# Copying the attention value sums out of their bank on VectorE instead of ScalarE, with new call orders on all engines

## The diff under test

`keep_yT`, the copy of the value sums from `p_pt` to `yT`, leaves ScalarE's list of calls and enters VectorE's; its waits are the same. The calls of all five engines are put in new orders (the sequence of calls on each engine, none added or dropped, apart from the moved copy). Three waits are added: VectorE's `merge` of part 0 waits for the exponentials of two head pairs before, VectorE's `invert0` for GpSimd's scaling of two heads before, GpSimd's `scale` for `probs` of two heads before.

```diff
@@ VectorE
+            def keep_yT(b, hp, par):
+                dve.wait_ge(y_mm, b * HP + hp + 1)
+                if hp == 0:
+                    wait(dve, out_mm, b - 1)
+                nc.vector.tensor_copy(yT[:, par, hp], p_pt[:, 0:256]).then_inc(yT_made, 1)
+
...
                 dve.wait_ge(later_kept, C + 1)
+                if part == 0:
+                    wait(dve, exp1_made, 2 * (b * HP + hp) - 2)
...
                 dve.wait_ge(exp0_made, G + 1)
+                wait(dve, scaled_made, 2 * G - 2)
...
@@ GpSimd
                 pool.wait_ge(recip0_made, G + 1)
+                wait(pool, probs_made, G - 1)
...
@@ ScalarE
-            def keep_yT(b, hp, par):
-                act.wait_ge(y_mm, b * HP + hp + 1)
-                if hp == 0:
-                    wait(act, out_mm, b - 1)
-                fn(yT[:, par, hp], p_pt[:, 0:256], ACT.Copy).then_inc(yT_made, 1)
...
@@ TensorE, steps (start of one sequence)
                 if not first(b):
-                    mix_values(b - 1, 4, 1 - par, 10)
+                    transpose_probs(b - 1, 10, 5)
                     scores(b - 1, 7, 2)
-                    transpose_probs(b - 1, 10, 5)
-                scores(b, 0, 0)
-                if not first(b):
                     transpose_probs(b - 1, 11, 5)
                     mix_values(b - 1, 5, 1 - par, 12)
-                project_q(b, 2, par)
+                scores(b, 0, 0)
...
@@ ScalarE, steps
                 exps(b, 6, 0)
+                exps(b, 7, 0)
+                keep_later(b, 4, 1)
                 if more:
                     keep_values(b + 1, 1 - par)
...
@@ VectorE, steps
                 merge(b, 4, 2)
+                keep_yT(b, 2, par)
                 weigh1(b, 6, par)
                 combine(b, 6)
...
@@ GpSimd, steps
                 scale(b, 6, par)
+                multiply_k(b, 6)
                 add_rotated(b, 6, 0)
-                multiply_k(b, 6)
                 add_rotated(b, 6, 1)
+                multiply_k(b, 7)
                 scale(b, 7, par)
+                scale(b, 8, par)
+                scale(b, 9, par)
                 add_rotated(b, 7, 0)
...
```

More of the change, by code:

```diff
@@ L300, in steps @@
             def steps(b, par, more, more2):
+                replicate(b, 3, par)
+                place(b, 3, par)
+                place(b, 4, par)
+                place(b, 2, par)
+                replicate(b, 4, par)
+                place(b, 6, par)
+                replicate(b, 5, par)
                 if more2:
                     load_ln(b + 2, par)
[L303 to L308, removed]
+                place(b, 5, par)
                 replicate(b, 6, par)
-                place(b, 5, par)
+                place(b, 7, par)
                 replicate(b, 7, par)
@@ L543, in steps @@
                     transpose_probs(b - 1, 13, 6)
-                    mix_values(b - 1, 6, 1 - par, 14)
-                scores(b, 0, 2)
+                project_q(b, 2, par)
                 if more:
                     positions(b + 1, 1 - par)
+                scores(b, 0, 2)
+                if not first(b):
+                    mix_values(b - 1, 6, 1 - par, 14)
+                project_q(b, 3, par)
                 scores(b, 1, 0)
-                if not first(b):
-                    transpose_probs(b - 1, 14, 7)
-                project_q(b, 3, par)
                 scores(b, 1, 1)
@@ L558, in steps @@
                     codes(b + 1, 1 - par)
+                if not first(b):
+                    transpose_probs(b - 1, 15, 7)
                 scores(b, 2, 0)
+                scores(b, 2, 1)
+                if more:
+                    transpose_positions(b + 1)
+                project_q(b, 4, par)
                 if not first(b):
@@ L562, in steps @@
                 if more:
[L563 to L566, removed]
                     turn(b + 1, 0)
+                scores(b, 2, 2)
                 transpose_probs(b, 0, 0)
-                scores(b, 2, 2)
+                scores(b, 3, 0)
+                transpose_probs(b, 1, 0)
                 project_q(b, 5, par)
-                transpose_probs(b, 1, 0)
-                scores(b, 3, 0)
+                mix_values(b, 0, par, 2)
                 if more:
                     turn(b + 1, 1)
-                mix_values(b, 0, par, 2)
                 scores(b, 3, 1)
@@ L596, in steps @@
                 mix_values(b, 2, par, 6)
+                scores(b, 5, 0)
                 project_q(b, 7, par)
+                if not first(b):
+                    project_out(b - 1, 1 - par, 1, more)
                 transpose_probs(b, 6, 3)
-                scores(b, 5, 0)
                 scores(b, 5, 1)
                 if not first(b):
-                    project_out(b - 1, 1 - par, 1, more)
+                    project_out(b - 1, 1 - par, 2, more)
                 transpose_probs(b, 7, 3)
-                scores(b, 5, 2)
                 if more:
                     project_k(b + 1, 0, 1 - par)
+                scores(b, 5, 2)
                 if not first(b):
-                    project_out(b - 1, 1 - par, 2, more)
+                    transpose_out(b - 1)
+                scores(b, 6, 0)
                 mix_values(b, 3, par, 8)
@@ L611, in steps @@
                     project_q(b + 1, 0, 1 - par)
-                scores(b, 6, 0)
-                if not first(b):
-                    transpose_out(b - 1)
                 scores(b, 6, 1)
                 transpose_probs(b, 8, 4)
+                scores(b, 6, 2)
+                if more:
+                    project_q(b + 1, 1, 1 - par)
+                transpose_probs(b, 9, 4)
+                scores(b, 7, 0)
+                scores(b, 7, 1)
+                mix_values(b, 4, par, 10)
                 if more2:
                     transpose_x(b + 2, par)
-                scores(b, 6, 2)
-                transpose_probs(b, 9, 4)
-                scores(b, 7, 0)
                 if more:
-                    project_q(b + 1, 1, 1 - par)
-                scores(b, 7, 1)
+                    project_k(b + 1, 1, 1 - par)
                 if more2:
                     logits(b + 2, par)
-                if more:
-                    project_k(b + 1, 1, 1 - par)
             def finish(b, par):
-                mix_values(b - 1, 4, 1 - par, 10)
-                scores(b - 1, 7, 2)
                 transpose_probs(b - 1, 10, 5)
                 project_last(b - 1, 1 - par, 0, 2)
+                scores(b - 1, 7, 2)
                 transpose_probs(b - 1, 11, 5)
@@ L788, in steps @@
             def steps(b, par, more, more2):
+                if not first(b):
+                    keep_probsT(b - 1, 12)
+                    exps(b - 1, 14, 0)
                 keep_later(b, 0, 0)
                 if not first(b):
-                    keep_probsT(b - 1, 12)
+                    exps(b - 1, 14, 1)
+                    keep_probsT(b - 1, 13)
+                    exps(b - 1, 15, 0)
                 keep_later(b, 0, 1)
[L793 to L797, removed]
                 keep_later(b, 0, 2)
@@ L801, in steps @@
                 keep_later(b, 1, 0)
+                exps(b, 0, 0)
+                exps(b, 1, 0)
+                exps(b, 0, 1)
+                keep_later(b, 1, 1)
+                keep_later(b, 1, 2)
                 if not first(b):
                     keep_probsT(b - 1, 14)
[L804 to L810, removed]
                 keep_k(b, 2)
@@ L813, in steps @@
                     keep_codes(b + 1, 1 - par)
+                exps(b, 1, 1)
+                if more:
+                    slot_exps(b + 1)
                 keep_later(b, 2, 0)
                 if not first(b):
-                    keep_yT(b - 1, 7, 1 - par)
-                exps(b, 1, 1)
+                    keep_probsT(b - 1, 15)
+                keep_later(b, 2, 1)
                 if more:
                     keep_positions(b + 1)
-                keep_later(b, 2, 1)
                 exps(b, 2, 0)
+                exps(b, 3, 0)
                 if more:
@@ L840, in steps @@
                 keep_probsT(b, 2)
-                exps(b, 5, 0)
+                keep_later(b, 3, 1)
+                keep_later(b, 3, 2)
                 keep_probsT(b, 3)
-                keep_later(b, 3, 2)
                 if more:
-                    absolutes(b + 1, 1 - par, 0)
+                    absolutes(b + 1, 1 - par, 1)
+                    absolutes(b + 1, 1 - par, 2)
                     keep_whole(b + 1, 3)
-                    absolutes(b + 1, 1 - par, 1)
                 keep_k(b, 3)
@@ L857, in steps @@
                 exps(b, 6, 1)
+                if more:
+                    absolutes(b + 1, 1 - par, 3)
                 keep_probsT(b, 5)
@@ L860, in steps @@
                 if more:
-                    absolutes(b + 1, 1 - par, 2)
-                    absolutes(b + 1, 1 - par, 3)
+                    trig(b + 1, 1 - par)
+                exps(b, 8, 0)
                 exps(b, 7, 1)
-                keep_yT(b, 2, par)
```

(176 more changed lines are left out.)

65 lines of the change are left out of this document (16 added, 49 removed).

## The program it belongs to

```python
# x: 32 sequences x 256 tokens x 128; 16 heads of D=64, 4 key/value heads, 4 "nodes" per head, top 2 of them per token
xn = layernorm(x)
q, k, v = xn @ wq, xn @ wk, xn @ wv                    # k, v repeated over 4 query heads
logits = (xn @ wr)  -> [heads, tokens, 4]
tk_vals, tk_idx = top_k(logits, 2); tk_w = softmax(tk_vals)
member = one_hot(tk_idx).sum() > 0; pos = cumsum(member) - member   # a position per node
for n in range(4):
    qr, kr = rope(q, pos[..., n]), rope(k, pos[..., n])
    scores = where(causal & member_n(key), qr @ kr.T * SCALE, -1e9)
    outs[n] = softmax(scores) @ v                      # the value sums
y = (tk_w * outs at tk_idx).sum(nodes)
attn = y @ wo
ffn  = ((relu(s * W1 + b1) * W2).sum + b2) @ Wout + bout,   s = xn @ Win + bin
return x + attn + ffn
```

## The kernel as it stood

| | before |
|---|---|
| time, median of 3 runs | 2443.32 us (2443.22 to 2444.89) |
| profiled execution | 2443.67 us, its span 2441.8 us |
| granted TensorE clock, mean | 0.999 |
| TensorE busy | 2272.5 us (93%) |
| ScalarE busy | 2222.7 us (91%) |
| VectorE busy | 2019.4 us (83%) |
| GpSimd busy | 1764.8 us (72%) |
| DMA queue, share of 16 engines | 28.0% |

### One profiled run, no edit

One profiled execution on the slowest core, in us unless ns is written; L12 is line 12 of the kernel. 1 busy time (PEld: TensorE's weight loads), 2 busy tenths in 40 slices (PEclk: granted clock), 3 DMA queues, 4 the chain that ended last, 5 costly groups with the idle time before them and its releaser, 6 DMA issues.

```text
span 2441.8 us, 57150 instructions
## 1 busy us (share of the span) xinstructions
PE 2272.5 (93%) x17506; PEld 1436.2 (59%) x17506; DVE 2019.4 (83%) x5459; ACT 2222.7 (91%) x6725; POOL 1764.8 (72%) x1807
## 2 busy tenths in 40 slices
PE   3899999999999999999999999999999999999998
PEld 1465666655666656666656566556666556666565
DVE  7798888898888898888988888988888988888876
ACT  3899999999999999999999999999999999999997
POOL 4677777777777777777777787777777777777775
PEclk9999999999999999999999999999999999999999
DMA  5223232232232222322232322222322323222220
GB/s 145 60 55 70 63 70 68 55 69 64 68 70 66 58 69 63 70 61 66 59 70 65 70 66 57 68 65 66 70 67 57 70 62 70 64 66 57 68 68 23
DMA packets 87247, 160.95 MB, mean 66 GB/s; under 512 B 21440, under 2 KB 52032, under 8 KB 86944
## 3 DMA queue, kind: packets, MB, share of 16 engines
q1 hardware_dynamic: 86944, 157.30, 28.0%
HBM read 14.61 MB, written 4.19 MB: 8 GB/s over the span
## 4 chain that ended last, share of the span: by engine, by line
PE 46%; ACT 21%; DVE 15%; issue 8%; POOL 6%; ACTq 0%; POOLq 0%; DVEq 0%
PE p_sum L440 12%; PE p_alt L440 9%; PE p_pt L457 6%; PE p_pt L468 5%; PE p_qk L408 4%; ACT hT L720 3%; DVE prod_q L1036 3%; DVE merged L1045 3%; POOL rot L1378 3%; ACT later L727 3%; POOL prod_k L1369 3%; PE p_qk L409 3%; DVE neg_max L1053 3%; ACT cs L714 3%; PE p_sum L448 2%
## 5 line engine op out<-in xcount | busy, mean ns | idle before, releaser
L1385 POOL TENSOR_SCALAR scaled<-exp,recip,wslot 128x128 f32<-128x128 f32 (+1 forms) x1024 | 510.2, 508 | 582.3 <-DVE recip L1060 582.3
L1369 POOL TENSOR_TENSOR prod_k<-k_sb,pair_cs 128x1024 f32<-128x1024 f32 x256 | 605.6, 2365 | 22.2 <-ACT k_sb L756 21.9
L1053 DVE TENSOR_REDUCE neg_max<-merged 128x4 f32<-128x1024 f32 (+1 forms) x512 | 473.5, 941 | 2.2
L440 PE MATMUL p_sum<-rot 64*128 64x256 f32 (+1 forms) x2048 | 416.1, 485 | 0.0
L440 PE MATMUL p_alt<-rot 64*128 64x512 f32 (+1 forms) x2048 | 414.5, 483 | 0.0
L1378 POOL TENSOR_TENSOR rot<-prod_q 128x512 f32<-128x512 f32 x256 | 328.8, 1284 | 38.7 <-PE p_sum L448 32.0
L1036 DVE TENSOR_TENSOR prod_q<-p_qk,pair_cs 128x1024 f32<-128x1024 f32 x256 | 311.3, 1216 | 44.7 <-PE p_qk L409 25.6
L1378 POOL TENSOR_TENSOR rot<-prod_k 128x512 f32<-128x512 f32 x256 | 326.3, 1275 | 18.3
L468 PE MATMUL p_pt<-probsT,v_sb 128*64 128x256 f32 (+1 forms) x2048 | 223.6, 339 | 87.5 <-ACT probsT L751 87.5
L457 PE MATMUL p_pt<-cst,probs 128*128 128x128 f32 x1536 | 267.8, 283 | 28.6 <-ACT yT L762 18.0
L751 ACT ACTIVATE probsT<-p_pt 128x384 f32<-128x384 f32 x512 | 247.2, 483 | 45.2 <-PE p_pt L457 44.6
(11 more groups left out here) (159 smaller groups left out, 5069.2 us busy)
## 6 DMA issues: line engine op xcount, KB each, us to landing
pair_cs<-cs SPq DMA_DIRECT2D x1024, 128.0 KB, 2.3
code_pair<-code SPq DMA_DIRECT2D x512, 8.0 KB
x_ln<-in_L_attn_x_dram SPq DMA_DIRECT2D x32, 128.0 KB, 2.3
x_out<-in_L_attn_x_dram SPq DMA_DIRECT2D x32, 128.0 KB, 2.2
out_dram<-x_out SPq DMA_DIRECT2D x32, 128.0 KB, 2.2
wq_sb<-in_L_attn_wq_dram SPq DMA_DIRECT2D x1, 512.0 KB, 3.3
wo_sb<-in_L_attn_wo_dram SPq DMA_DIRECT2D x1, 512.0 KB, 4.4
cst<-shape_constants SPq DMA_DIRECT2D x1, 384.0 KB, 3.5
```

What stands on the lines that cost most here:

```text
L440: mm(to, q, key, start=(factor is code_pair), stop=False)
L1053: nc.vector.tensor_reduce(neg_max[:, m, to], merged[:, m, cols].rearrange("p (a j) -> p a j", a=4), AX.X, ALU.max, negate=True).then_inc(m ...
L1369: tt(prod_k[:, :, :].rearrange("p c (s i) -> p c s i", s=2), k_sb[:, kv % 2].rearrange("p c (o i) -> p c o i", o=1).broadcast_to([128, 2, ...
L1385: ts(scaled[:, r, cols], exp0[:, r, cols], recip0[:, r, n:n + 1], wslot[:, par, n, g, 0:1], ALU.mult, ALU.mult).then_inc(scaled_made, 1)
```

## Forecast, written ahead of the run

TensorE was taken to bound the kernel, ScalarE close behind; 3.6 us less waiting in four sequences made 29 us over 32, cut to 23 for the edges: 2443 - 23 = 2420 us, between 2392 and 2450.

## Measured

The edit saved 1.3% of the run time.

The changed kernel takes 2412.06 us (2411.30 to 2414.46), the kernel before 2443.89 us beside it; the ratio is 0.9871, with a 95% interval of 0.9859 to 0.9883. The profiled execution has a span of 2409.5 us.

A forecast was written before the change was run, and what follows sets the result against it.

The forecast's parts named there:

- a small loss at the edges: At the edges of the new order: a little taken off the 29 us gain, leaving 23 us.
- lets a third of the wait for probsT go: TensorE's wait for ScalarE's probsT copies, 10.7 us in 290 us: a third, 3.6 us, goes as ScalarE idles more.
- the 3.6 us forecast: TensorE's idle time in the 290 us steady stretch: 3.6 us won from the wait for probsT.
- the 23 forecast: Whole run: 23 us gained, from 2443 to 2420 us, after a little off for the edges.
- only TensorE's idle time can be won: Steady part: no matmul goes away, so at most 14.3 of 290 us, some 115 us over 32 sequences.
- the 29 us of the sum: TensorE's idle time over 32 sequences: 0.9 us won in each makes 29 us.
- TensorE's wait for yT would stay: TensorE's wait for yT copies, 1.9 us in 290 us: unchanged, as VectorE's queue is as full as ScalarE's.
- no more than 475 ns: Each 256-column copy on VectorE: 32 add at most 15.2 us in the stretch, bringing VectorE to 258 us, 89%.
- The new waits on semaphores: The added waits look back two heads or pairs and should find their work done.
- The other side: VectorE's in-order queue: 256 copies each 0.1 us later, TensorE ends 26 us later, about 2469 us; chance of slower 0.22.

## Afterwards

### Why the predicted time was right and its reason wrong

- **The main cause is the new orders, not the engine of the copy.** With the new orders and the copy left on ScalarE the kernel takes 2413.18 us, with the copy on VectorE 2412.06 us, against 2443.89 us before; with the copy moved to VectorE in the old orders it takes 2469.79 us. The prediction had it the other way round: it drew the whole gain from the 97 us of copies that ScalarE loses, and gave the new orders a small loss at the edges. The number came out right by luck. In the middle of the run a sequence takes 74.08 us before, 73.02 us with the new orders alone and 72.81 us with the copy moved too, so the move adds 0.2 us of 1.27 us there, and the end of the run takes that back.
- **The step that failed: ScalarE, with its idle time up, lets a third of the wait for probsT go.** TensorE's wait for these copies stayed at 87.4 us with the move alone, though ScalarE was freed of 68 us of work. The new orders took away 68.9 of 87.5 us, 79% and not a third, with the copy on VectorE, and 67.3 us with the copy on ScalarE, which was then 91% busy as before. So the wait hung on where the calls stand. In the kernel before, TensorE waited 1.51 us in a sequence at the value sums whose copy ScalarE makes behind the sine and cosine tables, and 0.58 and 0.59 us at two places where value sums stand right behind their transposes. For one of these two a run shows the cause (below); that the tables make the longest of the three is read from the order of the calls.
- **A second miss cancelled it.** The prediction put no new wait of TensorE into its sum. In the changed kernel TensorE waits 66.8 us for VectorE's merges and products, against 9.2 us before. The net, 3.4 us more of TensorE's work in 290 us, is close to the 3.6 us forecast, and 31.8 us of gain to the 23 forecast, by two errors of opposite sign.
- **That only TensorE's idle time can be won held in part.** TensorE went from 275.7 to 279.1 us busy of 290 us. Over the whole run 20.2 of the 32.3 us came out of its idle time, less than the 29 us of the sum, and 12.1 us out of its busy time for the same matmuls, which the prediction put at nothing. A sequence takes 74.08 us before and not 72.5, so the stretch holds 3.9 sequences and not four; that changes little. That TensorE's wait for yT would stay didn't hold: 18.0 us became 5.4 us, and with the copy on ScalarE in the new orders it was 4.9 us, so it was the order here too.
- **The load of VectorE and ScalarE.** The copy was put at no more than 475 ns and took 413 ns. VectorE came to 93% of the stretch and not 89%, as its normalisation of x went from 376 to 1618 ns per instruction. With it moved to a hole the kernel took 2411.63 us: this did not hold the gain back. ScalarE came to 92% and not 89%. Its load does count when VectorE has the copies: with eight copies per sequence that nobody reads added on ScalarE, the changed kernel took 2434.79 us.
- **The new waits on semaphores.** They were said to find their work done, and no row of the changed kernel's waits shows one of the three as what ended an idle time.
- **The other side was real for the move.** The prediction priced copies that come late in VectorE's full queue at 2469 us; the move in the old orders took 2469.79 us, through late merges (27.3 us) and products (12.7 us). The wait for yT, on which the price was worked out, fell to 13.5 us, so that the two numbers meet is luck too.
- **The orders work as a whole.** One call of TensorE put back in the changed kernel (value sums directly behind their transposes) gave 2438.57 us, with 36.4 us more of waits for the transposed copy. One call of ScalarE put back (the sine and cosine tables) gave 2568.60 us, with 102.9 us of waits for the output's copy, which were 0.6 us. The value sums moved away from their transposes in the kernel before gave 2451.98 us, and with those of a second head pair moved too 2503.38 us, where the waits for the transposed copies were already down to 18.6 us but those for the key copy had grown to 76.7 us. With the orders of GpSimd and the DMA queue left as they were it was 2520.74 us.
- **Open.** No smaller set of moved calls that gives the gain was found, and the old and new order of one engine by itself were not compared. The new order of GpSimd and that of the DMA queue were not tried apart, nor the new orders without the three added waits. What the 12.1 us of TensorE's busy time are stays open.

### What to carry to other kernels

When engines run fixed orders against each other, the busy share of the engine that is waited for doesn't tell what freeing it is worth: look up what stands ahead of the awaited call in its order. A change that moves work and sets new orders is two changes; test the orders with the work left where it was, before the gain is put down to the move. And moving one call out of a visible wait can lose, as the engine then comes sooner to its next calls and can meet another late result there. So follow the wait to its next two or three neighbours on every engine, the half idle ones too.

### What the runs showed of the hardware that was not expected

VectorE's normalisation of x, two instructions of 128x128, took 3.27 us together in a sequence of the changed kernel and 0.59 us in one before. VectorE and GpSimd in the changed kernel at that place:

```profile
1266.57 3.27 DVE L929 TENSOR_SCALAR xn<-x_ln,mean,rstd 128x128 f32<-128x128 f32 x2
```

```profile
1264.66 2.39 POOL L1371 TENSOR_TENSOR prod_k<-k_sb,pair_cs 128x1024 f32<-128x1024 f32 x1
1266.98 1.30 POOL L1380 TENSOR_TENSOR rot<-prod_q 128x512 f32<-128x512 f32 x1
1268.20 1.30 POOL L1380 TENSOR_TENSOR rot<-prod_k 128x512 f32<-128x512 f32 x1
1269.67 2.40 POOL L1371 TENSOR_TENSOR prod_k<-k_sb,pair_cs 128x1024 f32<-128x1024 f32 x1 [0.17 <-POOL rot L1380]
```

GpSimd worked through without a break there until 1269.50 us, and VectorE's two instructions ended at 1269.84 us. The row of two hides how uneven they are: in each of the last 30 sequences that it is made for, the first took 2.90 to 3.02 us and the second 0.33 to 0.34 us. Where GpSimd stood idle, in the run with the normalisation moved, the median of all was 333 ns. The Trainium skill's page "SBUF — State Buffer", section "Who interferes with whom", says that a `tensor_scalar` of VectorE in a two-port mode and a GpSimd instruction exclude each other from a shared pair of ports, and that the one which comes second is blocked for the whole of the other. The trace agrees that VectorE is kept out while GpSimd works, with 3.0 us against 0.33 us. It shows more than one instruction's worth: the first of the two began at 1266.57 us and ended only at 1269.59 us, when three instructions of GpSimd, of 2.39, 1.30 and 1.30 us, had ended one after the other. That these instructions run in the two-port mode is not shown by any run.
